# Cross-attention and block-quantised FFN: ScalarE runs the second tile's last four exponentials between the copies of two late query groups in the first tile

## The chip, the cores and the metric

The kernel runs on 8 cores of one Trainium2 chip. The metric is the device time in microseconds of the slowest core; the program is launched once for all cores.

## The reference

Each core has half of one batch: 1024 rows of x (width 512), the 77 context rows of its batch, and the score biases of its rows (16 heads, 77 keys).

```python
q = layernorm(x) @ wq_w.T / sqrt(32)          # 16 heads of 32
k, v = ctx @ wk_w.T, ctx @ wv_w.T
attn = softmax(q k^T + bias, axis=-1)         # per head, 77 keys
x = x + (attn v) @ proj_w.T + proj_b
h = lowprec_linear(layernorm(x), w_fc, b_fc)  # 512 -> 2048
h = gelu(h, approximate=False)
x = x + lowprec_linear(h, w_proj, b_proj)     # 2048 -> 512
# lowprec_linear rounds activation and weight to 3 mantissa bits,
# with one exponent for each 32 elements along K
```

## The kernel before

The 1024 rows are eight tiles of 128 (t = 0 to 7). The queries are made in two halves of four tiles, in four head groups each; the second half's groups are made late, groups 0 and 1 in the loop at t = 0 and groups 2 and 3 at t = 1, into two PSUM banks that the scores use too. For each tile TensorE makes the scores, VectorE adds the bias and finds the maxima, ScalarE takes the exponentials in place (16 instructions, four to a head group), TensorE transposes the probabilities group by group, ScalarE copies each transposed group from PSUM to SBUF, and TensorE multiplies by the values. Every engine works through its own list in program order, and semaphores tie the lists together; `exp_ready` counts the head groups whose exponentials are done, and the transposes of group g of tile t wait for 4t + g + 1. Beside this VectorE and GpSimd quantise the eight chunks of the FFN weights, which GpSimd does in two passes per half chunk, each chunk after VectorE has its scales (`hmag`). The FFN of all tiles follows.

Of the kernel before, what the change touches and what calls it, by code (L numbers as in the profile page):

```python
# [31 lines left out]
def xattn_ffn(nc, x, ctx_t, bias, wq, wk, wv, wp, proj_b, w_fc, b_fc, w_proj, b_proj, out, b_scratch):  # L32
# [36 lines left out]
    with stack:  # L69
# [149 lines left out]
        Q_AT = {0: (0, 1), 1: (2, 3)}  # L219
# [3 lines left out]
        Q_BANKS = (0, 2)  # L223
# [257 lines left out]
        def _(act):  # L481
# [7 lines left out]
            def evacuate_q(half, g, b):  # L489
                act.wait_ge(q_done, half * G + g + 1)  # L490
                nc.scalar.copy(q_hi[:, half, g, :], bank[b]).then_inc(q_hi_ready, 1)

            def exponentials(t, first, groups):

                for g in range(first, first + groups):
                    act.wait_ge(max_ready, 2 * t + g // 2 + 1)
                    for h in range(g * HG, (g + 1) * HG):
                        part = prob[:, t % 2, h * KEYS:(h + 1) * KEYS]
                        last = nc.scalar.activation(part, part, ACT.Exp, bias=nmx[:, t % 2, h:h + 1])  # L499
                    last.then_inc(exp_ready, 1)  # L500

            def evacuate_probs(t, g):
                if g == 0:
                    at_least(act, av_done, 2 * t)
                act.wait_ge(t2_done, G * t + g + 1)
                pieces = PIECES[g % 2]
                nc.scalar.copy(prob_t[0:PR, g // 2, pieces[0]:pieces[-1] + 1, :].rearrange("p c n -> p (c n)"),  # L507
                               bank[TP_BANKS[g % 2]][0:PR, 0:len(pieces) * P]).then_inc(prob_t_ready, 1)

            def evacuate_o(t):  # L510
                act.wait_ge(to_done, t + 1)
                at_least(act, pj_done, t)
                nc.scalar.copy(o_hi[:].rearrange("p a b -> p (a b)"), bank[TO_BANK]).then_inc(o_hi_ready, 1)
# [11 lines left out]
            def normalize2(t):  # L525
                act.wait_ge(ln2_scales, t // 2 + 1)
                at_least(act, xq_ready, t - 1)
                nc.scalar.activation(xn2[:, t % 2, :], x_all[:, t, :], ACT.Identity, bias=nmr2[:, t:t + 1],
                                     scale=rs2[:, t:t + 1]).then_inc(xn2_ready, 1)

            def evacuate_xq(t):
                act.wait_ge(t3_done, t + 1)
                at_least(act, u_done, 4 * (t - 1))
                nc.scalar.copy(xq_t[:, t % 2].rearrange("p a b -> p (a b)"),
                               bank[T3_BANKS[t]].bitcast(BF16)[:, 0:D]).then_inc(xq_t_ready, 1)

            def gelu(t, k):
                act.wait_ge(u_done, 4 * t + k + 1)
                nc.scalar.activation(u_bank(t, k), u_bank(t, k), ACT.Gelu).then_inc(gelu_ready, 1)  # L539
# [41 lines left out]
            for t in range(TILES):  # L581
                last, more = t == TILES - 1, t + 1 < TILES
                evacuate_probs(t, 0)
                evacuate_probs(t, 1)
                if t == 0:
                    exponentials(t, 2, 2)
                elif t == 1:
                    exponentials(t, 3, 1)
                elif last:
                    gelu(0, 0)  # L590
                    gelu(0, 1)
                evacuate_probs(t, 2)
                if last:
                    gelu(0, 2)
                evacuate_probs(t, 3)
                if last:
                    gelu(0, 3)
                if t == 0:
                    act.wait_ge(wp_loaded, 16)
                    nc.scalar.copy(wp_hi[:], wp_raw).then_inc(wp_hi_ready, 1)  # L600
                if more:
                    exponentials(t + 1, 0, 2)
                if t == 0:
                    exponentials(t + 1, 2, 1)
                for g in Q_AT.get(t, ()):
                    evacuate_q(1, g, Q_BANKS[g % 2])
                if t == 0:
                    evacuate_o(t)
                if more and t > 0:
                    exponentials(t + 1, 2, 1)  # L610
                if t in T3_AT:
                    evacuate_xq(T3_AT[t])
                if t in NORM_AT and t < TILES - 3:
                    normalize2(NORM_AT[t])
                if t >= 1:
                    evacuate_o(t)
                if 1 <= t < TILES - 1:
                    exponentials(t + 1, 3, 1)
                if t in NORM_AT and t >= TILES - 3:
                    normalize2(NORM_AT[t])  # L620
# [595 lines left out]
```

## Time and profile before

| | before |
|---|---|
| median of 3 runs | 199.56 us (199.0 to 211.61) |
| the profiled execution: time, span of its slowest core (core 5) | 199.54 us, 197.8 us |
| spans of the eight cores in that execution | 195.7 to 197.8 us |
| TensorE matmul (PE) busy | 179.8 us, 91% |
| VectorE (DVE) busy | 149.2 us, 75% |
| GpSimd (POOL) busy | 133.8 us, 68% |
| ScalarE (ACT) busy | 99.6 us, 50% |
| exponentials, line 499 | 128 instructions, 34.0 us, 350 ns each |

The span runs from the first instruction of that core to its last, and the time of the execution is a little longer. PE counts matmuls and transposes, PEld the weight loads that overlap them. Busy shares are averages over the whole span; the part that is changed lies between about 51 and 59 us of it.

### The profile page before, as it was taken

How to read it: one execution, taken by the hardware profiler on the slowest of the kernel's cores; microseconds unless marked ns; L12 is line 12 of the kernel's file. 1: busy time of each engine (PE TensorE's matmuls, PEld its weight loads, DVE VectorE, ACT ScalarE, POOL GpSimd, SP SyncE). 2: the span in 40 equal slices, each digit the busy share in tenths (PEclk: the TensorE clock that was granted, in tenths of full speed). 3: DMA queues.
4: the chain of work that ended last, by engine and by line, in shares of the span. 5: the costliest groups of instructions: out<-in, count | busy, mean ns of one | idle time of the engine just before them, and what ended most of it. 6: DMA issues, size and time to landing. Idle time of an engine off the chain costs nothing.

```text
span 197.8 us, 4077 instructions; the slowest of 8 cores (195.7 to 197.8 us)
## 1 busy us (share of the span) xinstructions
PE 179.8 (91%) x1092; PEld 125.7 (64%) x1092; DVE 149.2 (75%) x266; ACT 99.6 (50%) x253; POOL 133.8 (68%) x132
## 2 busy tenths in 40 slices
PE   5889959988979999997799899989989999999993
PEld 5879537866868798986588877754334444344451
DVE  1785898597695799978895945895989889877831
ACT  2047213558755375758576869334937345143040
POOL 6550555988995999999889345544489977936430
PEclk9999996999999999999999999999999999999999
DMA  5899999329999889997933700052228344293521
GB/s 151 206 300 346 319 292 302 118 57 255 265 190 332 300 203 231 256 297 180 173 63 64 45 0 2 0 56 53 55 55 100 61 108 89 80 111 96 159 106 55
DMA packets 42476, 30.31 MB, mean 153 GB/s; under 512 B 33678, under 2 KB 34775, under 8 KB 42455
## 3 DMA queue, kind: packets, MB, share of 16 engines
q1 hardware_dynamic: 42255, 30.00, 64.7%
q8 instruction: 9, 0.15, 0.3%
q14 instruction: 12, 0.10, 0.2%
q10 hardware_dynamic: 136, 0.03, 0.1%
q0 software_dynamic: 64, 0.03, 0.1%
HBM read 19.91 MB, written 2.12 MB: 111 GB/s over the span
## 4 chain that ended last, share of the span: by engine, by line
PE 49%; issue 15%; DVE 11%; POOL 8%; ACT 5%; DMA 5%; SPq 5%; DVEq 1%; ACTq 0%; POOLq 0%
PE psum L1047 12%; PE psum L1022 12%; POOL hid L388 6%; DMA x_all<-x 5%; PE psum L977 4%; SPq L253 3%; PE psum L966 2%; PE psum L937 2%; PE psum L934 2%; ACT prob L499 2%; PE psum L941 2%; POOL hq L391 2%; SPq L256 2%; PE psum L995 1%; PE psum L1000 1%
## 5 line engine op out<-in xcount | busy, mean ns | idle before, releaser
L466 POOL TENSOR_TENSOR hq<-hid,hmag 128x512 bf16<-128x512 f32 x24 | 24.8, 1047 | 18.7 <-DVE hid L796 18.7
L499 ACT ACTIVATE prob<-prob,nmx 128x77 f32<-128x77 f32 x128 | 34.0, 350 | 6.4 <-DVE nmx L688 6.4
L388 POOL TENSOR_TENSOR hid<-hid,hmag 128x1024 f32<-128x1024 f32 x16 | 30.6, 1914 | 6.1 <-DVE hmag L736 6.1
L391 POOL TENSOR_TENSOR hq<-hid,hmag 128x1024 bf16<-128x1024 f32 x16 | 30.7, 1917 | 2.6 <-POOL hid L388 0.5
L539 ACT ACTIVATE psum<-psum 128x512 f32<-128x512 f32 x32 | 18.4, 582 | 25.0 <-PE psum L1022 24.8
L1022 PE MATMUL psum<-wfc_t,xn 128*128 128x512 bf16 x128 | 30.3, 380 | 0.0
L1047 PE MATMUL psum<-wpj_t,prob 128*128 128x512 bf16 x128 | 29.1, 379 | 0.0
L977 PE MATMUL psum<-pairs 124*128 124x66 f32 (+1 forms) x160 | 20.8, 271 | 1.2 <-ACT pairs L507 1.1
L1047 PEld LDWEIGHTS psum<-wpj_t,prob 128*128 128x128 bf16 x128 | 12.5, 98 | 14.6
L977 PEld LDWEIGHTS psum<-pairs 124*128 124x128 f32 x160 | 19.5, 191 | 2.2 <-issue 2.0
L1022 PEld LDWEIGHTS psum<-wfc_t,xn 128*128 128x128 bf16 x128 | 11.5, 98 | 13.6 <-issue 2.3
L725 DVE TENSOR_REDUCE psum<-hid 128x32 f32<-128x1024 f32 x14 | 17.0, 1215 | 2.7 <-DMA hid<-w_fc 1.6
L777 DVE TENSOR_REDUCE psum<-psum 128x32 f32<-128x1024 f32 x13 | 16.0, 1228 | 3.8 <-ACT psum L539 3.6
L507 ACT COPY pairs<-psum 124x256 f32<-124x256 f32 (+1 forms) x32 | 13.4, 424 | 7.8 <-PE psum L966 7.7
L796 DVE TENSOR_TENSOR hid<-psum,hmag 128x512 f32<-128x512 f32 x24 | 15.9, 686 | 1.8 <-DVE hmag L790 1.4
L966 PE MATMUL psum<-ident,prob 128*124 128x128 f32 x80 | 13.5, 275 | 4.0 <-ACT pairs L507 1.8
L994 PE MATMUL psum<-wp_hi,o_hi 128*128 128x512 f32 x32 | 14.1, 442 | 0.0
L419 POOL TENSOR_TENSOR xn<-xn,xmag 128x512 f32<-128x512 f32 x8 | 8.4, 1048 | 7.5 <-DVE xmag L763 7.5
L966 PEld LDWEIGHTS psum<-ident,prob 128*124 128x124 f32 x80 | 9.4, 141 | 6.3 <-issue 5.8
L951 PE MATMUL psum<-keys_hi,q_hi 128*128 128x308 f32 x32 | 10.9, 341 | 2.5 <-DVE q_lo_first L669 2.3
L688 DVE TENSOR_REDUCE nmx<-prob 128x8 f32<-128x616 f32 x16 | 12.6, 788 | 0.6
L995 PE MATMUL psum<-wp_lo,o_hi 128*128 128x512 f32 x32 | 12.6, 395 | 0.0
(122 smaller groups left out, 354.2 us busy)
## 6 DMA issues: line engine op xcount, KB each, us to landing
bias_in<-bias SPq DMA_DIRECT2D x8, 616.0 KB, 6.3
hid<-w_fc SPq DMA_DIRECT2D x8, 512.0 KB, 10.3
hid<-w_proj SPq DMA_DIRECT2D x8, 512.0 KB, 4.9
x_all<-x SPq DMA_DIRECT2D x8, 256.0 KB, 7.4
out<-x_all SPq DMA_DIRECT2D x8, 256.0 KB, 2.3
wfc_t<-wk SPq DMA_DIRECT2D x1, 1024.0 KB, 9.6
wpj_t<-wq SPq DMA_DIRECT2D x2, 512.0 KB, 11.2
wfc_t<-wv SPq DMA_DIRECT2D x1, 1024.0 KB, 11.5
```

Of the source, the lines that this page charges most:

```text
L388: nc.gpsimd.tensor_tensor(w, w, magic, ALU.add).then_inc(wchunk_sum, 1)
L391: nc.gpsimd.tensor_tensor(by_block(hq[:, c % 2, half], NB // 2), w, magic, ALU.subtract).then_inc(wchunk_q, 1)
L466: nc.gpsimd.tensor_tensor(by_block(hq[:, t % 2, part], XB), by_block(hid_slot[t % 3][:, part], XB), spread(hmag[:, t % 2, k * XB:(k + 1) * ...
L499: last = nc.scalar.activation(part, part, ACT.Exp, bias=nmx[:, t % 2, h:h + 1])
L539: nc.scalar.activation(u_bank(t, k), u_bank(t, k), ACT.Gelu).then_inc(gelu_ready, 1)
L725: nc.vector.tensor_reduce(w_maxima(c)[:, hf * (NB // 2):(hf + 1) * (NB // 2)], by_block(hid[:, c % 2, half], NB // 2), AX_X, ALU.max, appl ...
L777: nc.vector.tensor_reduce(h_maxima(t, hf), by_block(u_pair(t, hf), NB // 2), AX_X, ALU.max, apply_absolute_value=True).then_inc(h_amax, 1)
L796: nc.vector.tensor_tensor(by_block(hid_slot[t % 3][:, k * D:(k + 1) * D], XB), by_block(u_bank(t, k), XB), spread(hmag[:, t % 2, k * XB:(k ...
L966: last = nc.tensor.transpose(bank[TP_BANKS[g % 2]][0:PR, i * P:(i + 1) * P], prob[:, t % 2, first:first + PR], ident[:])
L977: last = nc.tensor.matmul(bank[AV_BANK + g // 2][:, heads], prob_t[0:PR, g // 2, c, :], vals[0:PR, c, 0:HEADS_IN[c], g // 2, :], start=c = ...
L1022: last = nc.tensor.matmul(u_bank(t, k), xq_t[:, t % 2, c, :], wfc_t[:, k * WCH:(k + 1) * WCH, c, :], start=False, stop=c == DC - 1)
L1047: last = nc.tensor.matmul(bank[D_BANKS[t]], hq_t[:, t % 2, c, :], wpj_t[:, c, :], start=False, stop=c == FC - 1)
```

## The change

At t = 0 ScalarE copied the two late query groups (line 606) one after the other. Now it copies the first, takes the four exponentials of tile 1's head group 3, and copies the second. At t = 1 it took those four exponentials (line 588) between the copies of the second and the third transposed group; there it now does nothing between them. The number and the shapes of the instructions stay the same, and the lists of the other engines are not changed.

```diff
@@ ScalarE's list, for t in range(TILES) @@
                 evacuate_probs(t, 0)
                 evacuate_probs(t, 1)
                 if t == 0:
                     exponentials(t, 2, 2)
-                elif t == 1:
-                    exponentials(t, 3, 1)
                 elif last:
                     gelu(0, 0)
                     gelu(0, 1)
...
                 if t == 0:
                     exponentials(t + 1, 2, 1)
-                for g in Q_AT.get(t, ()):
+                late_q = Q_AT.get(t, ())
+                for g in late_q[:1]:
+                    evacuate_q(1, g, Q_BANKS[g % 2])
+                if t == 0:
+                    exponentials(t + 1, 3, 1)
+                for g in late_q[1:]:
                     evacuate_q(1, g, Q_BANKS[g % 2])
                 if t == 0:
                     evacuate_o(t)
```

## Rows read from the trace of the kernel before

**Rows 1.** Timeline of ScalarE, 48 to 95 us: start, duration, work, [idle before it].
```profile
51.28 0.57 ACT L491 CAST q_hi<-psum 128x512 fp32r<-128x512 f32 x1
53.33 0.59 ACT L491 CAST q_hi<-psum 128x512 fp32r<-128x512 f32 x1 [1.48 <-PE psum L941]
...
56.38 0.48 ACT L507 COPY pairs<-psum 124x384 f32<-124x384 f32 x1 [1.16 <-PE psum L966]
56.75 1.11 ACT L499 ACTIVATE prob<-prob,nmx 128x77 f32<-128x77 f32 x4
```
**Rows 2.** Timeline of TensorE, 52 to 92 us.
```profile
58.17 0.52 PE L966 MATMUL psum<-ident,prob 128*124 128x128 f32 x3 [1.25 <-ACT pairs L507]
```
**Rows 3.** Waits, 50 to 120 us: waiter <- releaser: total, times, longest.
```profile
POOL hid L388 <- DVE hmag L736: 3.3, 2, 2.3
...
PE psum L966 <- DVE o_lo L710: 1.1, 1, 1.1
...
DVE rz L697 <- PE psum L977: 0.9, 1, 0.9
```

## The prediction

> Around the change TensorE is nearly dense and ScalarE mostly waits for it. At tile 1 that turns round once: TensorE starts the transposes of head group 3 at 58.17 us after 1.25 us of idling [rows 2]. The trace names a ScalarE copy as the releaser, but by the code that transpose needs the four exponentials, which run from 56.75 to 57.86 us, and the copy of the second transposed group, over at 56.86 us [rows 1].
>
> The change moves 1.11 us of exponentials into a hole: after the first query copy ScalarE idles 1.48 us until TensorE has the second group ready [rows 1]. Their maxima are there, since the same half's group 2 has just used them. They would run from about 51.8 to 52.9 us, so the second copy at 53.33 us should not move [rows 1]. Then the transposes depend only on the copy that ends at 56.86 us and could start about 0.3 us later, the delay seen after 57.86 us: 57.2 instead of 58.17 us, 1.0 us earlier [rows 1, 2].
>
> Does it last? The end of tile 1's products released VectorE's reciprocal after 0.9 us of waiting; behind it in VectorE's list come the scales of weight chunk 3, for which GpSimd waited 2.3 us [rows 3]. So GpSimd's weight work, which then runs unbroken for over 30 us, starts some 0.9 us earlier as well, and TensorE's one later wait there over 1 us, 1.1 us for o_lo, hangs on that same work [rows 3]. Both chains move together, so I expect 0.9 us of the 1.0 at the end: 199.56 - 0.9 = 198.7 us. That is half a per cent.
>
> The strongest way to the other side: the second query copy releases VectorE and then the next scores with almost no slack, so if the exponentials outlast the hole on some core and the gain is swallowed later, the kernel ends near 200.2 us.
>
> I predict 198.7 us, 197.8 to 199.8 us; chances: faster by over 2% 0.02, within 2% 0.96, slower by over 2% 0.02.

## The result and the profile after

The change made the kernel a little faster.

| | before | changed |
|---|---|---|
| median of 20 runs each | 199.72 us (199.0 to 212.8) | 198.72 us (197.87 to 215.47) |
| ratio to before, 95% interval | | 0.9935, 0.9916 to 0.9954 |
| the profiled execution: time, span of its slowest core | 199.54, 197.8 us (core 5) | 200.2, 198.5 us (core 2) |
| spans of cores whose granted clock was 1.00 (rounded) there | 195.7 to 197.4 us | 195.6 to 196.6 us |
| TensorE busy, ScalarE busy | 179.8, 99.6 us | 180.5, 99.6 us |

The ratio is taken over undisturbed executions, those in which no whole die ran at a lower clock; on the chip of the first four experiments they were rare, so there the text compares the spans of cores whose mean granted clock was 0.9985 or above ("at full clock"). It is a gain of 1.3 us (0.9 to 1.7), a little more than the 1.0 us between the medians. The profiled execution of the changed kernel is one of its longer ones: on four of its cores TensorE's granted clock fell for some microseconds, on core 2 at 54 to 58 us. So the rows after are those of core 4, whose clock stayed at 1.00.

ScalarE after, core 4 (start, duration, work, [idle before it]), the lines that answer to [rows 1]:

```profile
50.05 0.56 ACT L491 CAST q_hi<-psum 128x512 fp32r<-128x512 f32 x1
50.51 1.11 ACT L499 ACTIVATE prob<-prob,nmx 128x77 f32<-128x77 f32 x4
52.08 0.59 ACT L491 CAST q_hi<-psum 128x512 fp32r<-128x512 f32 x1 [0.46 <-PE psum L944]
...
55.13 0.48 ACT L507 COPY pairs<-psum 124x384 f32<-124x384 f32 x1 [0.88 <-PE psum L969]
55.77 0.37 ACT L507 COPY pairs<-psum 124x256 f32<-124x256 f32 x1 [0.16 <-PE psum L969]
```

The four exponentials fill 1.11 us of the hole, and ScalarE still idles 0.46 us before TensorE has the second group ready. The second copy starts 2.03 us after the first (52.08 - 50.05), where it was 2.05 us before (53.33 - 51.28, core 5) [rows 1]: the hole was free. Later the third transposed group is copied 0.64 us after the second (55.77 - 55.13).

TensorE after, core 4, which answers to [rows 2]:

```profile
54.55 0.49 PE L969 MATMUL psum<-ident,prob 128*124 128x128 f32 x3
54.87 0.59 PE L980 MATMUL psum<-pairs 124*128 124x66 f32 x4
55.30 0.97 PE L969 MATMUL psum<-ident,prob 128*124 128x128 f32 x5
56.10 1.90 PE L980 MATMUL psum<-pairs 124*128 124x66 f32 x16
57.81 1.18 PE L937 MATMUL psum<-xn_hi,wq_hi 128*128 128x512 f32 x4
```

The two transposes of group 2 and the three of group 3 are now one run of five, with no idle time ahead of the last three. Before, the three stood alone at 58.17 us behind a wait of 1.25 us.

VectorE and then GpSimd after, core 4, two timelines:

```profile
57.20 1.22 DVE L728 TENSOR_REDUCE psum<-hid 128x32 f32<-128x1024 f32 x1
58.32 0.25 DVE L700 RECIPROCAL rz<-psum 128x16 f32<-128x16 f32 x1
```

```profile
57.98 1.92 POOL L391 TENSOR_TENSOR hq<-hid,hmag 128x1024 bf16<-128x1024 f32 x1
60.92 1.92 POOL L388 TENSOR_TENSOR hid<-hid,hmag 128x1024 f32<-128x1024 f32 x1 [1.02 <-DVE hmag L739]
```

ScalarE's second query copy and GpSimd's start of chunk 3 on the same core before:

```profile
51.31 0.59 ACT L491 CAST q_hi<-psum 128x512 fp32r<-128x512 f32 x1 [1.48 <-PE psum L941]
```

```profile
61.19 1.91 POOL L388 TENSOR_TENSOR hid<-hid,hmag 128x1024 f32<-128x1024 f32 x1 [2.08 <-DVE hmag L736]
```

After the change the reciprocal follows VectorE's own work without a wait. GpSimd waits 1.02 instead of 2.08 us for the scales of chunk 3, and starts it 8.84 us after the second query copy (60.92 - 52.08) instead of 9.88 us (61.19 - 51.31). TensorE's later wait for o_lo, 1.4 us on that core before, is 0.8 us.

### The profile page after: what moved, and what is told of

Its sections match the earlier page's. It is cut to its first block, busy times and chain, and to the rows that moved or that the text cites. A ratio compares the mean times of both kernels' runs of the same rounds, so it can differ in the third digit from the quotient of the medians.

```text
span 198.5 us, 4077 instructions; the slowest of 8 cores (195.6 to 198.5 us)
## 1 busy us (share of the span) xinstructions
PE 180.5 (91%) x1092; PEld 126.4 (64%) x1092; DVE 149.2 (75%) x266; ACT 99.6 (50%) x253; POOL 133.8 (67%) x132
## 4 chain that ended last, share of the span: by engine, by line
PE 54%; DMA 12%; issue 11%; DVE 9%; SPq 6%; POOL 4%; ACT 3%; DVEq 1%; ACTq 0%; POOLq 0%
PE psum L1050 12%; PE psum L1025 12%; PE psum L980 5%; SPq L307 3%; DMA b_scratch<-o_rows 3%; PE psum L969 3%; DMA hid<-w_fc 3%; DMA hid<-w_proj 3%; DMA x_all<-x 3%; POOL hid L388 2%; PE psum L1003 2%; PE psum L998 2%; PE psum L997 2%; PE psum L1079 2%; PE psum L1071 2%
## 5 line engine op out<-in xcount | busy, mean ns | idle before, releaser
L954 PE MATMUL psum<-keys_hi,q_hi 128*128 128x308 f32 x32 | 11.5, 358 | 2.5 <-DVE q_lo_first L672 2.0
L682 DVE TENSOR_TENSOR prob<-psum,bias_in 128x616 f32<-128x616 f32 x16 | 12.7, 791 | 1.0 <-PE psum L956 1.0
```

## The experiments

**Is it the dependency, or ScalarE's time?** The changed kernel, with four idle exponentials where the real ones used to be (the tile `idle_out` is new and read by nobody):

```diff
+                elif t == 1:
+                    act.wait_ge(ident_ready, 2)
+                    for i in range(4):
+                        nc.scalar.activation(idle_out[:, i, :], ident[:, 0:KEYS], ACT.Exp, bias=ident[:, i:i + 1])
```

> The change, plus four idle exponentials of a constant (same shape) at the old place on ScalarE, so that ScalarE is as busy there as before while the transposes of head group 3 of tile 1 no longer depend on what it does. Theory (the gain is the dependency of those transposes on the four exponentials): TensorE still starts them about 1.0 us earlier, the third copy only costs it some 0.1 to 0.2 us in the products, and most of the gain stays: about 198.9 us, ratio near 0.995. Rival (the gain is ScalarE's time at that place, which held back the copies behind it): the gain is gone, about 199.7 us, ratio 1.000.

ScalarE, then TensorE of this run, core 4:

```profile
54.59 0.48 ACT L508 COPY pairs<-psum 124x384 f32<-124x384 f32 x1 [1.14 <-PE psum L974]
54.96 1.11 ACT L591 ACTIVATE idle_out<-ident 128x77 f32<-128x77 f32 x4
55.97 0.74 ACT L508 COPY pairs<-psum 124x256 f32<-124x256 f32 x2
```

```profile
54.76 0.97 PE L974 MATMUL psum<-ident,prob 128*124 128x128 f32 x5
55.56 2.21 PE L985 MATMUL psum<-pairs 124*128 124x66 f32 x16
```

ScalarE is as busy as before and the third copy as late (1.38 us behind the second), yet the five transposes run on in one, on all eight cores. The products take 2.21 instead of 1.90 us, since they wait a little for that copy. GpSimd starts chunk 3 9.06 to 9.19 us after the second query copy on all eight cores, beside 9.87 us at the earliest on those of the kernel before. The one undisturbed execution took 199.28 us beside 200.05 us of the kernel before, and cores at full clock had a mean span of 195.69 us (9 cores, standard error 0.32) beside 196.19 us (16 cores, 0.10); these times point the same way but are not clear of the noise. The wait was the dependency on the exponentials.

**Does GpSimd's chain carry the gain?** The changed kernel, with one extra operation ahead of chunk 3 on GpSimd (the semaphore `held` is new, its declaration is left out here):

```diff
                 pool.wait_ge(wchunk_mag, c + 1)
+                if c == 3:
+                    pool.wait_ge(t1_done, TILES)
+                    nc.gpsimd.tensor_tensor(xn[:, 0, :], xn[:, 0, :], xn[:, 1, :], ALU.add).then_inc(held, 1)
+                    pool.wait_ge(held, 1)
```

> The change, plus one extra GpSimd add (128x512, about 1.05 us by the rows of that shape) after it has the scales of weight chunk 3 and before it quantises that chunk; TensorE, ScalarE and VectorE keep their lists. Theory (TensorE's and GpSimd's chains move together and the end follows the later one): GpSimd's unbroken stretch begins as late as before, and at least half of the gain is given back: 199.2 to 199.7 us, ratio 0.997 to 1.000. Rival (the gain is TensorE's alone, GpSimd has slack): 198.7 us, ratio 0.9935.

GpSimd of this run, core 3:

```profile
57.64 1.92 POOL L396 TENSOR_TENSOR hq<-hid,hmag 128x1024 bf16<-128x1024 f32 x1
60.62 1.29 POOL L387 TENSOR_TENSOR xn<-xn 128x512 f32<-128x512 f32 x1 [1.06 <-DVE hmag L744]
62.06 1.92 POOL L393 TENSOR_TENSOR hid<-hid,hmag 128x1024 f32<-128x1024 f32 x1
```

The extra operation took 1.29 us, and the chunk began 1.44 us after its scales released GpSimd (62.06 - 60.62): a delay somewhat larger than the change's gain there. No core waited ahead of the transposes. Cores at full clock had a mean span of 196.64 us (5 cores, standard error 0.08), 0.45 us above the kernel before on the same chip. So the gain is gone, and more, although TensorE's wait is gone too. The rival, that the gain is TensorE's alone, falls. The one undisturbed execution even took 202.99 us, 2.9 us above that of the kernel before; six of its cores had a mean clock of 0.98 to 0.99, so TensorE's clock fell for a while on them. In the trace TensorE now waits 1.7 to 3.0 us for VectorE's o_rows at 76 to 80 us on cores 2, 6 and 7, and the clock falls to 0.50 behind that on cores 2 and 6.

**GpSimd's chain, with TensorE's wait left in place.** The kernel before; in tile 1 VectorE finishes the scales of chunk 3 ahead of the reciprocal that waits for TensorE:

```diff
                     weight_maxima(chunk, 0)
+                if t == 1:
+                    weight_maxima(chunk, 1)
+                    scale_weights(chunk)
                 invert_sums(t)
-                if chunk is not None:
+                if chunk is not None and t != 1:
                     weight_maxima(chunk, 1)
                 normalize_o(t)
-                if chunk is not None:
+                if chunk is not None and t != 1:
                     scale_weights(chunk)
```

> The kernel before, exponentials in their old place; only in tile 1 VectorE finishes the scales of weight chunk 3 before it waits for TensorE's products, so GpSimd starts that chunk up to 2 us earlier and TensorE's own 1.2 us wait stays. If GpSimd's chain alone sets the end: 1 us or more faster, 198.7 us or less, ratio 0.995 or less. If TensorE's does: 199.7 us, ratio 1.000. By my theory (both must move) in between, near 199.3 us, ratio 0.998.

TensorE, then GpSimd of this run, core 6:

```profile
56.31 0.52 PE L969 MATMUL psum<-ident,prob 128*124 128x128 f32 x3 [1.18 <-ACT pairs L507]
```

```profile
59.87 1.92 POOL L388 TENSOR_TENSOR hid<-hid,hmag 128x1024 f32<-128x1024 f32 x1 [0.54 <-DVE hmag L736]
```

TensorE waits as before, and GpSimd starts chunk 3 1.5 us earlier: 8.34 us after the second query copy (59.87 - 51.53) instead of 9.87 us (62.10 - 52.23, core 6 of the kernel before). Cores at full clock had a mean span of 195.50 us (6 cores, standard error 0.20) beside 196.19 us, 0.7 us shorter. That lies between what I expected of GpSimd alone (1 us or more) and of both (0.4 us): of 1.5 us about half reached the end. The trace shows where the rest went. GpSimd, core 6:

```profile
76.48 1.92 POOL L388 TENSOR_TENSOR hid<-hid,hmag 128x1024 f32<-128x1024 f32 x1 [0.81 <-DVE hmag L736]
```

GpSimd now waits 0.81 us here (0.79 us on core 7) for VectorE's scales of chunk 5, where on core 6 of the kernel before it did not wait.

**A longer wait.** The kernel before, with eight idle exponentials ahead of the four:

```diff
                 elif t == 1:
+                    act.wait_ge(ident_ready, 2)
+                    for i in range(8):
+                        nc.scalar.activation(idle_out[:, i, :], ident[:, 0:KEYS], ACT.Exp, bias=ident[:, i:i + 1])
                     exponentials(t, 3, 1)
```

> The kernel before, plus eight idle exponentials of a constant (same shape, 2.1 us at the rows' rate) just ahead of tile 1's last four, so the wait of TensorE there grows from 1.2 to about 3.3 us. Theory (a microsecond on that wait is a microsecond at the end): 2.1 us slower, 201.8 us, ratio 1.0105. Rival (the time is set by the weight transfers or other work, and this wait passes on only in part): at most 0.7 us slower, 200.4 us, ratio 1.0035 or less.

TensorE's timeline, and then its stretches (busy time of each engine, PEclk the granted clock), core 4:

```profile
59.11 0.52 PE L970 MATMUL psum<-ident,prob 128*124 128x128 f32 x3 [3.26 <-ACT pairs L508]
59.47 3.46 PE L981 MATMUL psum<-pairs 124*128 124x66 f32 x16
```

```profile
core 4: us, PE busy (x) PEld busy (x) DVE busy (x) ACT busy (x) POOL busy (x), PEclk, DMA share, GB/s
56.00:58.00 2.00, 0.00 (x0) 0.00 (x0) 1.89 (x3) 2.00 (x10) 1.94 (x2) 1.00 1.64 189
58.00:60.00 2.00, 0.89 (x6) 0.92 (x7) 0.41 (x1) 1.31 (x6) 1.91 (x1) 0.88 0.89 285
60.00:62.00 2.00, 2.00 (x11) 2.00 (x11) 0.00 (x0) 2.00 (x9) 0.00 (x0) 0.50 0.98 356
```

The wait grew to 3.26 us as meant, but something else came with it: the granted clock fell to 0.50, and the sixteen products took 3.46 instead of 1.90 us. The clock fell on all four cores that were at full clock just then (products 2.71 to 3.52 us). Their spans were 198.4 to 201.8 us beside 196.19 us, 2.2 to 5.6 us longer. The dose is no clean measure of what passes to the end.

**The reverse of the change.** The same edit with `range(4)`, and beside it the changed kernel as it is, on another chip.

> The kernel before, plus four idle exponentials of a constant (same shape, 1.05 us) just ahead of tile 1's last four: the reverse of the change. TensorE's wait there grows from about 1.2 to about 2.3 us. Theory (that wait passes to the end one to one): 1.05 us slower on cores whose TensorE keeps its clock, ratio near 1.005; and clearly more, 2 us or above, if the granted clock falls after the longer wait as it did after one of 3.26 us. Rival (the wait passes on only in part): under 0.5 us slower, ratio 1.0025 or less.

> The changed kernel as it is, beside the other run on the same chip. Theory: in the trace no core waits ahead of the transposes of head group 3 of tile 1, and the time is 0.9 to 1.3 us under the kernel before, ratio 0.9935 to 0.9955. Rival (the difference measured so far is the spread between executions and chips): ratio 0.998 to 1.002.

The changed kernel came to a ratio of 0.9965 (0.9937 to 0.9994): 0.7 us faster than the 200.28 us of the kernel before on that chip, less than the 0.9 to 1.3 us I expected. The upper end of the interval lies within the rival's range, but cores at full clock had mean spans of 196.50 us (62 cores, standard error 0.08) and 197.18 us (81 cores, 0.07), and that difference of 0.7 us is clear of the noise. The reverse came to 1.017 (1.0142 to 1.0198), 3.4 us slower. Two cores of it, first core 0 and then core 4, TensorE:

```profile
57.95 0.52 PE L970 MATMUL psum<-ident,prob 128*124 128x128 f32 x3 [2.18 <-ACT pairs L508]
58.30 1.90 PE L981 MATMUL psum<-pairs 124*128 124x66 f32 x16
```

```profile
58.58 0.81 PE L970 MATMUL psum<-ident,prob 128*124 128x128 f32 x3 [2.24 <-ACT pairs L508]
59.18 3.52 PE L981 MATMUL psum<-pairs 124*128 124x66 f32 x16
```

The wait is about 2.2 us on both. On core 0 the granted clock stayed at 1.00 through this stretch, and its span is 197.7 us, 0.5 us above the mean of undisturbed cores before. Over all executions the cores with a mean clock of 0.995 or above had a mean span of 198.1 us (11 cores, standard error 0.14), where those of the kernel before had 197.2 us (91 cores, 0.07): 0.9 us for a wait that is 1.0 us longer, near one to one. On core 4 the clock fell to 0.50 from 60 to 62 us and beyond, the products took 3.52 us, GpSimd waited 5.04 us for the scales of chunk 3, and the span is 200.8 us. The clock fell on four of the eight cores (products 2.10 to 3.52 us), and the slowest core sets the time.

To set the runs side by side without what differs ahead of the change, here are single cores, counted from the start of the second query copy (differences of times of the traces). Their TensorE kept its clock from there to the last few microseconds, and, but for core 0 of the last row, they are cores on which VectorE had made the scales of the chunk ahead, chunk 2, before that copy:

| | TensorE's wait | chunk 3 starts on GpSimd | last instruction |
|---|---|---|---|
| before, cores 4, 6 | 1.18, 1.18 | 9.88, 9.87 | 144.4, 144.6 |
| changed, core 4; on the second chip, cores 4, 6 | none | 8.84; 8.84, 8.83 | 143.5; 143.7, 143.4 |
| changed, four idle exponentials, cores 4, 6 | none | 9.09, 9.07 | 144.2, 143.7 |
| changed, extra GpSimd operation, core 7 | none | 10.34 | 145.0 |
| before, scales first, core 6 | 1.18 | 8.34 | 143.8 |
| before, four idle exponentials, cores 0, 2 | 2.18, 2.24 | 11.25, 10.94 | 145.9, 145.4 |

The choice of cores matters. Where the data of chunk 2 came late, so that VectorE had its scales only after the second query copy, GpSimd started chunk 3 later: at 10.49 to 10.92 us on three cores before, and at 9.72 to 10.83 us on three of the undisturbed cores of the changed kernel's first trace. What holds over all of them is the last step. On the 21 traced cores of the two kernels whose clock stayed up behind the copy (8 before, 13 changed) the last instruction came 134.5 to 135.2 us after GpSimd had started chunk 3.

## Why the prediction was right

**The main cause.** At tile 1 TensorE's transposes of the last head group waited 1.2 us for four exponentials that ScalarE, in program order, took only then. Moved into a hole of ScalarE's list, they are done long before. TensorE's wait is gone on every traced core, VectorE has the scales of weight chunk 3 sooner, and GpSimd starts quantising that chunk 1.04 us earlier (8.84 instead of 9.88 us after the second query copy on core 4). The end follows that start: on 21 traced cores with an undisturbed clock, before and changed, the last instruction came 134.5 to 135.2 us after it.

**The number.** The forecast was 198.7 us, 0.9 us faster, and the median is 198.72 us. That the two agree so closely is luck: over 20 runs the kernel before had 199.72 instead of 199.56 us, and the gain was 1.3 us (0.9 to 1.7), on a second chip 0.7 us (0.1 to 1.3). A gain of 0.9 us fits both.

**That the hole is free: right.** ScalarE idled 1.48 us between the two query copies and the four exponentials take 1.11 us; afterwards 0.46 us of idle time are left, and the second copy keeps its distance to the first (2.03 us, 2.05 before). The danger that was named, that the second copy would slip and delay the next scores, did not come about.

**That the exponentials held the transposes, not the copy the trace named: right.** The trace put TensorE's wait down to a ScalarE copy (line 507). The one nearest ahead of the transposes, which started at 58.17 us, was this (core 5):

```profile
57.76 0.36 ACT L507 COPY pairs<-psum 124x256 f32<-124x256 f32 x1
```

By the code the transposes need the exponentials, which ended at 57.86 us. With four idle exponentials of the same shape in the old place ScalarE was as busy and that copy as late as before, and the wait still vanished on all eight cores.

**The size of the earlier start: about right.** It was put at 1.0 us for TensorE, since a copy that ended at 56.86 us was taken to hold the transposes for another 0.3 us, and at 0.9 us for the chains behind. The whole wait of 1.2 us went, and GpSimd's start moved by 1.04 us. GpSimd still waits 1.02 us there: VectorE now comes to the reciprocal of tile 1 with no wait for TensorE, so its own list of work is the limit, and a still earlier TensorE would bring nothing at this place.

**That it lasts to the end because both chains move: right in its result, but only GpSimd's chain had to move.** With one extra GpSimd operation that began chunk 3 1.44 us after its release, TensorE's wait stayed away and the gain was gone: a mean span of 196.64 us on cores whose granted clock stayed at 1.00, where the kernel before had 196.19 us on that chip. With TensorE's wait left in place and only the scales of chunk 3 made earlier, GpSimd began 1.5 us sooner and such cores took 195.50 us, 0.7 us less. The prediction tied TensorE's later wait for o_lo to GpSimd's stretch of weight work, and the trace shows how. About 25 us into it GpSimd makes a small tile, nmr, which ScalarE waits for; behind that in ScalarE's list stands o_hi, for which VectorE's o_lo waits, and for o_lo waits TensorE. Core 4, first before, then after:

```profile
86.28 0.81 ACT L528 ACTIVATE xn<-x_all,nmr,rs 128x512 f32<-128x512 f32 x1 [2.60 <-POOL nmr L414]
87.66 0.69 DVE L710 TENSOR_TENSOR o_lo<-psum,o_hi 128x512 fp32r<-128x512 f32 x1 [2.11 <-ACT o_hi L513]
88.50 0.52 PE L966 MATMUL psum<-ident,prob 128*124 128x128 f32 x3 [1.36 <-DVE o_lo L710]
```

```profile
86.02 0.81 ACT L528 ACTIVATE xn<-x_all,nmr,rs 128x512 f32<-128x512 f32 x1 [1.97 <-POOL nmr L414]
87.42 0.69 DVE L713 TENSOR_TENSOR o_lo<-psum,o_hi 128x512 fp32r<-128x512 f32 x1 [1.52 <-ACT o_hi L513]
88.26 0.52 PE L969 MATMUL psum<-ident,prob 128*124 128x128 f32 x3 [0.79 <-DVE o_lo L713]
```

TensorE starts these transposes 27.31 us after GpSimd started chunk 3 before (88.50 - 61.19) and 27.34 us after (88.26 - 60.92); on all 24 traced cores of the two kernels it is 27.3 to 28.0 us, and TensorE waits there on every one. By these rows TensorE's microsecond at tile 1 would have gone into this wait, had it not let VectorE release GpSimd sooner. GpSimd's advance can be lost on the way, though: when only the scales were made earlier, GpSimd waited another 0.8 us for VectorE's scales of chunk 5, and about half of the 1.5 us reached the end.

**What the prediction did not have.** It took the price of this wait to be its length. It is not, for a longer one: with four idle exponentials put ahead of the real ones in the kernel before the wait was 2.2 us, and on four of eight cores the granted clock of TensorE then fell to 0.50, that is from 2.4 to 1.2 GHz. The products behind it took up to 3.52 instead of 1.90 us, and the kernel was 3.4 us slower (ratio 1.017), for a wait that was 1.0 us longer. The Trainium skill, page "TensorE: Matmul & The Clock Gate", section "Part 1: The HAM clock gate", says that activity releases the throttle and that the two levels are these; the trace agrees with 0.50 and 1.00. In the trace of the kernel before no core's clock fell after its 1.2 us, so this is no part of the forecast's sum; whether it fell there in other executions, and the gain of 1.3 us holds some of that, stays open.

## What to carry to other kernels

When an engine works in program order, look for instructions that stand directly ahead of another engine's wait although their inputs were ready long before, and for an idle stretch of the same engine, earlier and at least as long, into which they fit with some room; then check in the trace that the instruction behind the hole has not moved. Ask who else waits behind the engine that is freed: here a microsecond of TensorE's was worth it because it let VectorE release GpSimd's long stretch, while TensorE itself, in the kernel before, waited again for that stretch some 32 us later, for 0.6 to 1.4 us. The releaser that the trace names is inferred, and here it was a copy although the exponentials held the wait, so read the semaphore in the code before believing it.

## What the runs showed of the hardware

A wait of 1.2 us left TensorE's clock at 1.00 in every traced core of the kernel before; after one of 2.18 to 2.24 us it fell to 0.50 on four of eight cores, and after one of 3.24 to 3.26 us on all four cores that had been at full clock, for some 3 to 7 us each time. The length of one wait is not the whole of it: in the changed kernel's trace the clock also fell to 0.50 on two cores, at 53 to 58 us, behind waits of 1.2 to 1.3 us and then 0.5 us for VectorE, whose weight data had come late. The sixteen products of a tile took 1.90 us at the higher level and 3.52 us where the whole of them ran at the lower one. An add of two 128x512 f32 tiles took GpSimd 1.29 us, where the quantiser's add of the same size, whose second operand is one value repeated for each 32 elements, took 1.05 us.
